# First tile of each attention in two 8-head halves, the first half beside the last pair of heads; four tiles normalised in one batch

**Profiler page.** The page is one execution under the profiler, slowest core; times in us unless marked ns, Lnnn a source line. Parts: engine busy times, 40 slices in busy tenths (PEclk is TensorE's granted clock), DMA queues, the critical chain, the costliest instruction groups (busy, mean ns, idle before and its releaser), DMA issues.

```text
span 409.9 us, 6251 instructions
## 1 busy us (share of the span) xinstructions
PE 385.1 (94%) x2052; PEld 292.1 (71%) x2052; DVE 274.3 (67%) x428; ACT 190.0 (46%) x347; POOL 97.0 (24%) x162
## 2 busy tenths in 40 slices
PE   7999999999999898799999999999869899999997
PEld 6667667767676655566678888886536565689987
DVE  0685966968769468879994322325988989857361
ACT  1466666467556632322443556554434234556130
POOL 1030505325133404211111000000253322724100
PEclk8999999999999999899999999999989999999999
DMA  7922023032130220000000445370000000000101
GB/s 256 365 45 82 26 79 104 2 102 59 43 103 18 95 95 1 0 2 0 0 0 2 114 142 153 109 303 0 0 0 2 1 0 0 0 2 2 51 2 51
DMA packets 13061, 24.72 MB, mean 60 GB/s; under 512 B 5744, under 2 KB 7920, under 8 KB 12656
## 3 DMA queue, kind: packets, MB, share of 16 engines
q1 hardware_dynamic: 11952, 24.12, 18.1%
q10 hardware_dynamic: 1088, 0.31, 0.4%
HBM read 23.38 MB, written 1.05 MB: 60 GB/s over the span
## 4 chain that ended last, share of the span: by engine, by line
PE 77%; DVE 9%; ACT 5%; issue 4%; POOL 2%; DMA 2%; ACTq 0%; DVEq 0%; POOLq 0%
PE bank L1166 30%; PE s_banks L1166 27%; PE bank L1450 3%; PE s_banks L1231 3%; DMA hcols<-in_heads_dram 2%; PE s_banks L1171 2%; PE bank L1172 2%; PE bank L1173 2%; PE bank L1171 2%; PE s_banks L1173 2%; PE s_banks L1172 2%; DVE pxm L999 2%; DVE mx L983 1%; DVE sm L990 1%; DVE sx L979 1%
## 5 line engine op out<-in xcount | busy, mean ns | idle before, releaser
L1166 PE MATMUL bank<-VW,pT 128*128 128x256 f32 (+1 forms) x256 | 61.6, 394 | 2.8 <-ACT pT L668 2.2
L1166 PE MATMUL s_banks<-AC,hT 128*128 128x512 f32 (+1 forms) x128 | 57.6, 593 | 0.4 <-DVE sx L1015 0.4
L1166 PEld LDWEIGHTS bank<-VW,pT 128*128 128x128 f32 x256 | 48.9, 197 | 12.3 <-issue 3.2
L904 DVE COPY VW<-bank 64x512 f32 (+1 forms) x32 | 21.8, 682 | 44.5 <-PE bank L1166 44.3
L668 ACT COPY pT<-bank 128x512 f32<-128x512 f32 x32 | 17.6, 588 | 68.6 <-PE bank L1450 68.6
L1166 PEld LDWEIGHTS s_banks<-AC,hT 128*128 128x128 f32 x128 | 24.1, 190 | 24.4 <-issue 23.8
L366 POOL TENSOR_TENSOR ve<-mv,eps 128x1 f32<-128x1 f32 x22 | 4.2, 193 | 149.7 <-DVE mv L791 149.7
L1166 PE MATMUL bank<-ring,vT 128*128 128x256 f32 x128 | 34.3, 390 | 2.7 <-ACT AC L565 2.7
L1166 PE MATMUL s_banks<-ctxT,ring 128*128 128x256 f32 x128 | 32.5, 379 | 0.0
L840 DVE TENSOR_TENSOR scores_sb<-s_banks,mask 128x1024 f32<-128x1024 f32 x16 | 19.5, 1217 | 18.9 <-PE s_banks L1166 18.8
L1166 PE MATMUL bank<-ctxT,ring 128*128 128x256 f32 x128 | 30.5, 381 | 0.0
(11 more groups left out here) (144 smaller groups left out, 795.9 us busy)
## 6 DMA issues: line engine op xcount, KB each, us to landing
ring<-in_heads_dram SPq DMA_DIRECT2D x32, 512.0 KB, 3.5
fc<-in_fc_dram SPq DMA_DIRECT2D x2, 1024.0 KB, 6.1
X<-in_x_tok_dram SPq DMA_DIRECT2D x1, 1024.0 KB, 10.8
out_dram<-X SPq DMA_DIRECT2D x8, 128.0 KB, 1.9
xT<-in_xT_dram SPq DMA_DIRECT2D x1, 768.0 KB, 12.3
w<-in_w_dram SPq DMA_DIRECT2D x1, 640.0 KB, 5.5
rows<-in_rows_dram SPq DMA_DIRECT2D x4, 128.0 KB, 10.2
ctxT<-in_ctxT_dram SPq DMA_DIRECT2D x1, 256.0 KB, 2.8
```

The source lines that it names most:

```text
L904: nc.vector.tensor_copy(VW[rows_to, 0::2, hp, :].rearrange("p b a d -> p b (a d)"), vw_ps(layer, w)[0:S2]).then_inc(vw_even_out, 1)
L1166: return nc.tensor.matmul(out, lhsT, rhs, start=(k == 0), stop=(k == n - 1), **kw)
```

**Timings so far.**

| what | us |
|---|---|
| median of 3 runs | 411.73 (411.49 to 413.86) |
| the profiled execution, its own time | 411.64 |
| its span | 409.9 |
| PE busy | 385.1 (94%) |
| VectorE (DVE) busy | 274.3 (67%) |
| ScalarE (ACT) busy | 190.0 (46%) |
| GpSimd (POOL) busy | 97.0 (24%) |

**Reference program.**

```python
def _cross_attention(q_in, kv_in, wq, bq, wk, bk, wv, bv, wo, bo, bias_k, bias_v):
    qh = (q_in @ wq + bq).reshape(b, q_len, H, K)          # H = 16 heads, K = 128
    kh = (kv_in @ wk + bk).reshape(b, t, H, K)             # t = 64
    vh = (kv_in @ wv + bv).reshape(b, t, H, K)
    kh = concatenate([kh, bias_k], axis=1)
    vh = concatenate([vh, bias_v], axis=1)
    weights = softmax(einsum('bqhk,bthk->bhqt', qh, kh) / sqrt(K), axis=-1)
    return einsum('bhqt,bthk->bqhk', weights, vh).reshape(b, q_len, H * K) @ wo + bo

x = L0(x, ctx)      # 32 heads of 8, 8 KV heads, mask; x = layer_norm(x + out) * gamma + beta
x = x + _cross_attention(layer_norm(x), ctx, layer 1)
x = x + _cross_attention(layer_norm(x), ctx, layer 2)
x = x + gelu(layer_norm(x) @ w_fc1 + b_fc1) @ w_fc2 + b_fc2
```

**Modification.** In `tile0` of the last tile and in the last `pair1`, the last two heads' `vw` products move behind the second half of the first tile's logits, and the first half's logits (heads 0 to 7, in a PSUM bank of their own), softmax and exponentials are placed beside the last heads' `ac` and `bqk`. The batch before the first attention has four tiles instead of two (the other two lie where `fc1` is loaded later). Tiles 2 and 3 of the second attention are normalised at the start of the `pair1` loop. Tile 7's output projection, residual and normalisation of the small-head attention, and the bias row, move into tile 0's and tile 1's part of the attention. `first_half` and `first_half_weights` are made of the same operations as before.

```diff
-BATCHES = ((0, 2), (0, HALF), (HALF, HALF))
+BATCHES = ((0, HALF), (0, HALF), (HALF, HALF))
...
+        first_sx_ps = [[s_banks[:, 0, :], s_banks[:, 1, :]], [bank6[:, :], s_banks[:, 3, :]]]
...
# ScalarE, tile0 of the last tile
                 pT0_copy(i, 1)
+                if not next_tile:
+                    act.wait_ge(ln_in, 16)
+                    act.wait_ge(hT_mm, 2)
+                    for n in range(2):
+                        hT_out_of(first_hT_ps[n], n, n, 0)
                 ac_copy(h1, bass.ds(h1, 1), w1)
...
                 else:
-                    (the same four lines of hT_out_of)
+                    first_exp(0)
                 vo0_copy(i)
...
# ScalarE, attention, first tile
                             act.wait_ge(sub_done, n + 1)
                             nc.scalar.activation(px[:, HP:], px[:, HP:], ACT.Exp, scale=SCALE1).then_inc(exp_done, 1)
+                            if layer == 0:
+                                oT0_copy(TILES - 1, last_oT0_ps)
...
# VectorE, tile0 of the last tile
                 if not next_tile:
-                    dve.wait_ge(x1_done, 2)
+                    dve.wait_ge(x1_done, HALF)
                     batch_moments(0)
                 if not (first and p == 0):
                     out0(i - 1, 1 - p)
                 if next_tile:
                     masked0(i + 1, 1 - p, 0)
+                else:
+                    batch_normal(0)
...
+                else:
+                    first_half(0)
                 bias_v_add(h1, w1, 0)
                 bias_v_add(h2, w2, 0)
-                vw_even(h2, hp, w2)
-                if not next_tile:
-                    out0(i, p)
+                if next_tile:
+                    vw_even(h2, hp, w2)
+                else:
+                    first_half_weights(0)
...
# VectorE, first_tile, behind the second half's subtraction
+                for j in range(2):
+                    vw_even(heads + j, bass.ds(HP - 1, 1), w + j, 1 if layer else 2)
                 if layer == 0:
-                    residual0(TILES - 1)
...
+                    out0(TILES - 1, 1)
...
# VectorE, attention, tile 1
                         scores_out(n, b)
-                        if layer == 0 and first and p == 1:
-                            dve.wait_ge(x1_done, TILES)
+                        if first:
+                            if layer == 0:
+                                residual0(TILES - 1, last_wo0_ps)
+                            out_bias_of(layer)
+                            if layer == 0:
+                                normal0(TILES - 1)
...
-                        if not mlp:
+                        if not mlp and not first:
                             ln_moments(tile_of(ahead), ln_of1(n + 2))
                         sums(n)
...
# VectorE, heads of layer 2
+            for p in range(2):
+                n = TILES + 2 + p
+                ln_moments(tile_of(2 + p), ln_of1(n))
+                dve.wait_ge(hT_mm, n - 1)
+                ln_normal(xn[p][:], tile_of(2 + p), ln_of1(n))
...
+            pair1(LAYERS * HP - 2, HP - 2, 0)
+            first_half(1)
+            for j in range(2):
+                bias_v_add(LAYERS * H - 2 + j, SLOTS - 2 + j, 1)
+            first_half_weights(1)
             attention(1)
...
# TensorE, tile0 of the last tile
                     s0(i + 1, 1 - p, 0)
+                else:
+                    pe.wait_ge(bqk_out, i)
+                    for n in range(2):
+                        hT_turn(first_hT_ps[n], n, n)
                 turn0(i, p, 1)
                 if not (first and p == 0):
                     wo0(i - 1)
-                ac(h1, w1)
+                if next_tile:
+                    ac(h1, w1)
+                else:
+                    ac(h1, w1)
+                    first_scores(0, 0)
                 turn0(i, p, 2)
-                vw(h1, w1)
                 if next_tile:
+                    vw(h1, w1)
                     s0(i + 1, 1 - p, 1)
                 turn0(i, p, 3)
                 ac(h2, w2)
...
                 values0(i, b)
-                vw(h2, w2)
+                if next_tile:
+                    vw(h2, w2)
...
# TensorE, first_turn_values
                 def rest():
+                    if n == 0:
+                        wo0(TILES - 1, last_wo0_ps)
+                    bias_row(n // TILES)
                     pe.wait_ge(pm_done, n + 1)
                     half_turn(n, 1)
                     hT_turn_ahead(n + 2, 0)
...
# TensorE, attention, start
-                pe.wait_ge(ac_out, heads)
+                first_scores(layer, 1)
                 if layer == 0:
                     turn_back0(TILES - 1)
-                first_scores(layer)
-                if layer == 0:
-                    turn_o0(TILES - 1, 1)
-                    wo0(TILES - 1)
-                bias_row(layer)
+                for j in range(2):
+                    vw(heads - 2 + j, SLOTS - 2 + j, 1 if layer else 2)
+                pe.wait_ge(half_pm, 2 * layer + 1)
+                pe.wait_ge(bqk_out, (layer + 1) * HP)
+                half_turn(n0, 0)
                 pair(0, first=True)
...
# TensorE, last two pairs of heads of layer 2
+                if last:
+                    for j in range(2):
+                        ac(h + j, w + j, 1)
+                    bqk(k, h, w, 1)
+                    return
                 ac(h, w, 1)
                 keys(h + 2, after, 1)
                 vw(h, w, 1)
+                if ahead:
+                    first_scores(1, 0)
```

More of the change, by code:

```diff
@@ L62, in ln_of1 @@
 def ln_of1(n):
-    return TILES + n - 2
-BATCHES = ((0, 2), (0, HALF), (HALF, HALF))
-BATCH_END = (2, 2 + HALF, 2 + 2 * HALF)
+    return TILES + n - HALF
+BATCHES = ((0, HALF), (0, HALF), (HALF, HALF))
+BATCH_END = (HALF, 2 * HALF, 3 * HALF)
 def build(nc, x_tok, xT_d, ctxT_d, mask_d, w0_d, cols0_d, rows_d, heads_d, bo_d, ln_d, fc1_d, bfc1_d, fc2_d,
@@ L146, in build @@
         pxm = sb("pxm", [P, 2, H * KEYS])
-        vo0 = over("vo0", [P, 4, P], "pxm", 0, F32)
-        vblk_now = over("vblk_now", [P, KVH, CT], "pxm", 4 * P, F32)
+        vo0 = over("vo0", [P, 4, P], "pxm", H * KEYS + HP * S2, F32)
+        vblk_now = over("vblk_now", [P, KVH, CT], "pxm", HP * KEYS, F32)
         px = pxm[:, 0, :].rearrange("p (h t) -> p h t", t=KEYS)
@@ L159, in build @@
         fc1 = sb("fc1", [P, DC, F])
+        first_xn = xn[0:2] + [over(f"first_xn{j}", [P, D], "fc1", j * D, F32) for j in range(2)]
         bfc1 = sb("bfc1", [P, FC])
@@ L187, in build @@
         wo0_ps = bank7[:, D:2 * D]
+        last_oT0_ps = s_banks[:, 3, 0:D]
+        last_wo0_ps = s_banks[:, 3, D:2 * D]
         v0_ps = bank7[:, D:D + B * KVH * HD]
@@ L466, in _ @@
                 x_plus_bias(n - 2, 0)
+            for n in range(TILES + 2, TILES + 4):
+                rstd_of(ln_of1(n), eps1[:])
             with pool.Fori(SLOTS + 1, LAYERS * SLOTS) as r:
@@ L472, in _ @@
             for n in range(TILES + 2, TILES + 6):
-                rstd_of(ln_of1(n), eps1[:])
+                if n >= TILES + 4:
+                    rstd_of(ln_of1(n), eps1[:])
                 x_plus_bias(n - 2, 1)
@@ L542, in vo0_copy, with oT0_copy @@
                 nc.scalar.copy(vo0[:], vo0_ps.rearrange("p (j t) -> p j t", j=4)).then_inc(vo0_out, 1)
-            def oT0_copy(i):
+            def oT0_copy(i, ps=oT0_ps):
                 act.wait_ge(oT0_mm, i + 1)
-                nc.scalar.copy(oT0[:], oT0_ps.rearrange("p (c t) -> p c t", c=DC)).then_inc(oT0_out, 1)
+                nc.scalar.copy(oT0[:], ps.rearrange("p (c t) -> p c t", c=DC)).then_inc(oT0_out, 1)
             def kT_copies(h, w, layer=0):
@@ L572, in bqk_copy, with first_exp @@
                     .then_inc(bqk_out, 1)
+            def first_exp(layer):
+                act.wait_ge(half_sub, layer + 1)
+                nc.scalar.activation(px[:, 0:HP], px[:, 0:HP], ACT.Exp, scale=SCALE1).then_inc(half_exp, 1)
             def vw_odd(h, hp, w, layer=0):
@@ L614, in tile0 @@
                 else:
[L615 to L618, removed]
+                    first_exp(0)
                 vo0_copy(i)
-                vw_odd(h2, hp, w2)
+                if next_tile:
+                    vw_odd(h2, hp, w2)
                 bqk_copy(i, bass.ds(h1, 2))
+                if not next_tile:
+                    vw_odd(h1, hp, w1, 2)
+                    vw_odd(h2, hp, w2, 2)
             act.wait_ge(kv_cols_done, 2)
@@ L746, in _ @@
                     pair1(2 * r + k, 2 * r + k - HP, 2 * k)
-            for k in range(2):
-                pair1(LAYERS * HP - 2 + k, HP - 2 + k, 2 * k, last=k == 1)
+            pair1(LAYERS * HP - 2, HP - 2, 0)
+            first_exp(1)
+            pair1(LAYERS * HP - 1, HP - 1, 2, last=True)
             attention(1)
@@ L820, in batch_normal @@
                         dve.wait_ge(hTm_mm, j + 1)
-                    nc.vector.tensor_scalar(xn[j][:], tile_of(first + j), mv4[:, j, 0:1], rstd4[:, j:j + 1],
```

(117 more changed lines are left out.)

44 lines of the change are left out of this document (12 added, 32 removed).

**Predicted.** PE's queue was taken to bound the kernel, busy 94% of the span, with only idle time at the two attention starts able to shrink: 411.73 - 2.0 - 2.3 = 407.4 us, 8 times in 10 between 404.3 and 411.0.

**Outcome.** Faster: a run takes 1.5% less time than it did.

| | us |
|---|---|
| before, median | 411.91 (411.49 to 413.86, 4 runs) |
| changed, median | 405.63 (404.24 to 406.03, 4 runs) |
| ratio | 0.9845, 95% interval 0.9813 to 0.9878 |
| profiled execution, its span | 405.27, 403.5 (before 411.64, 409.9) |

The page of the changed kernel: shares of the span, then the 40 slices (10.1 us each).

What follows compares the result with a forecast made beforehand.

Steps and rivals of the forecast that it cites:

- only its idle time around the two starts can shrink: TensorE around both attention starts: 4.55 us idle in the first, 5.61 us in the second, 10.2 us together.
- First attention, 2.0 us forecast: Start of the first attention: shorter waits for tile 2 and tile 1's weights, less new waits; net gain about 2.0 us.
- the 1.36 us: First attention: the tile-2 transpose's 1.36 us wait for its normalised tile goes, with four tiles in the batch.
- most of the 2.06 us: First attention: most of the 2.06 us wait for tile 1's weights goes, since the earlier softmax lets DVE start tile 1 earlier.
- 1.4 us for new waits: First attention: 1.4 us charged for the four-tile batch, tile 7's turns around one ScalarE copy, and its output copy.
- Second attention, 2.3 us forecast: Start of the second attention: about half of tile 1's weight wait and part of the other idle time go; about 2.3 us.
- half of the 3.92 us wait: Second attention: about half of PE's 3.92 us wait stays, as ScalarE's casts and GpSimd's subtractions stand nearly where they did.
- 0.7 us of the other idle time: Second attention: of the other 1.7 us of PE idle time, about 1 us stays as new short waits.
- ScalarE's casts stay ahead of tile 1's exponentials: Second attention: ScalarE's two weight casts still precede tile 1's exponentials, one reason given for about half the wait staying.
- The rival: Tile 7's work delays VectorE, GpSimd's bias addition later tiles, and the early batch stalls PE: about 413 us; no own chance.

**Why the prediction was right, and where it was off.**

**The main cause.** The changed kernel takes 405.63 us against 411.91. The spans of the two profiled executions differ by 6.40 us, and 4.54 us of that lie between tile 7's first key products and tile 7's transposes in the first attention (88.15 us before, 83.61 after). With the first tile's early half put back behind the last head, and the rest of the change kept, this stretch took 85.17 us. So 3.0 us come from the rest of the change there (the batch of four normalised tiles, tile 7's moved residual and the moved products, together) and 1.6 us from the early half. Counted from the start of that stretch, VectorE began tile 1's softmax after 29.3 us before the change, 25.1 us with only the early half put back, and 23.1 us in the changed kernel. Before, VectorE had stood 1.45 us for GpSimd's rstd of tile 2 just ahead of tile 1's softmax, and TensorE 1.36 us for tile 2 and 2.06 us for tile 1's weights; both TensorE waits are gone also with the half put back. The parts of that rest were not run apart. In the traces 1.4 of the 3.0 us is TensorE's granted clock: from tile 1's to tile 2's transposes it needed 9.72 us at a mean of 0.82 before, behind the wait of 2.06 us, and 8.33 us at 1.00 after.

**Where the bound was placed: right in the main.** The forecast said that TensorE's queue bounds the kernel, that its work stays the same and that only its idle time around the two starts can shrink. From tile 1's transposes in the second attention to the end the two traces differ by 0.01 us. But TensorE's busy time fell too, from 385.1 to 381.4 us: 1.5 us of that in the stretch of the first attention that had the lower clock, 0.7 us ahead of it, and 1.4 us before tile 7's keys, where the kernel before has a mean clock of 0.63 from 8 to 12 us (that span is only 0.52 us shorter). Time at the lower clock counts as busy, so looking only at idle time hid it.

**First attention, 2.0 us forecast, 4.54 measured: the step that failed.** The sum had the 1.36 us and most of the 2.06 us go, less 1.4 us for new waits. Both waits went, and TensorE's idle time up to tile 1's transposes fell from 5.81 to 3.33 us, so the net charge was 0.9 us (new waits of 1.14 us for the batch of four, 0.68 between two turns, 1.04 and 0.46 for weight copies, against older ones of 0.33 to 0.67). The term left out is the clock, 1.4 us. The kernel before showed it (0.83 over 9.88 us), and the forecast took tile 1's wait at its own length only. TensorE's busy time in the stretch up to tile 1's transposes is also 0.7 us lower (31.34 to 30.66), and that is not explained. The forecast also gave the wrong reason for the end of the 2.06 us wait: it named the early half, but without the early half tile 1's transposes waited for nothing either.

**Clock, tested.** VectorE reductions that nothing uses were added to the changed kernel: three ahead of tile 1's weights gave TensorE a wait of 2.31 us there, four ahead of tile 0's second half a wait of 2.24 us at the same place. Behind the first the clock stayed at full speed and the cost was the wait; behind the second eight transposes took 1.97 us instead of 1.04 and the cost was the wait and 1.3 us more. In the eight traces there are eleven such waits (2.06 to 3.92 us) at the attentions' starts, and the clock fell behind eight; behind none of the shorter ones there. At the kernel's start, behind a wait of 2.1 to 2.5 us, it fell in three of seven traces. So in these traces such a wait makes the fall possible, not certain, and what else decides it stays open. The mean granted clock over whole runs was 0.992 in 28 runs of the kernel before and 0.997 in 10 of the changed one. That agrees with fewer falls, but it counts those at the kernel's start and in the second attention too, so how often the kernel before has the 1.4 us is not shown. The Trainium skill (TensorE: Matmul & The Clock Gate, Part 1) tells of two levels, 1.2 and 2.4 GHz; the transposes, nearly twice as long (1.97 against 1.04 us), agree with them.

**Second attention, 2.3 us forecast, 1.33 measured.** The forecast's own terms add up to more than its 2.3: half of the 3.92 us wait and 0.7 us of the other idle time are 2.7 us. The gain was near that where no weight transfer was late: in the kernel with the early half put back in the first attention alone, the stretch from tile 7's transposes there to tile 1's in the second attention took 83.06 us against 85.59 before the change, 2.5 us less. It comes from two places. The early half gave 1.3 us (put back behind the last head in the second attention alone, it cost that much, as waits of 0.60 and 0.77 us). The wait for tile 1's weights fell from 3.92 to 2.74 us with or without the early half. The likely reason is that tiles 2 and 3 are normalised ahead, so GpSimd has no rstd to make (0.7 us) between its two subtractions: the second of them starts 2.9 us after tile 2's logits start, instead of 4.0 us, while the first starts at the same place; this is read from the traces and was not run alone. The forecast had half of the 3.92 us go; 30% went, and not by the earlier softmax. That ScalarE's casts stay ahead of tile 1's exponentials, and that VectorE's operation meets GpSimd's subtraction again, was right: tile 1's weights took 3.01 us. GpSimd's subtraction ended at 296.53 and VectorE's operation at 297.61, 1.1 us later, where it takes 1.2 us alone. The Trainium skill (SBUF — State Buffer, Who interferes with whom) has it that a VectorE operation with two SBUF inputs and a GpSimd operation that reads SBUF contend for a port pair that only one of them can hold. The trace agrees: VectorE's operation took its 1.1 us only behind the end of GpSimd's.

**What the forecast did not see: a late transfer.** On VectorE the normalisations of the second attention's tiles 2 and 3 stand ahead of layer 2's head loop and its next bias addition, behind which a weight buffer is loaded again. TensorE waited 0.92 us for a transfer in the first trace of the changed kernel, and the stretch up to the second attention's tile 1 was 1.2 us longer there than in a trace without such a wait. With the normalisations behind the loop no product waited, but in two kernels that kept them ahead none waited either, and the medians (405.04 against 405.63 and 405.15 us) do not tell the two orders apart. That this order makes the transfer late is not shown.

**The rival** (slower, about 413 us: VectorE pushed behind and later tiles delayed by GpSimd's bias addition) did not come. GpSimd's bias addition did delay VectorE's addition of tile 0's output by 0.83 us, at 163.80, but tile 2's transposes waited for nothing. With the early half put back behind the last head VectorE had less lead, the delay was 1.35 us, and tile 2's transposes waited 0.61 us: the rival's mechanism is there, and small.

**The total.** 407.4 us was forecast, with 404.3 to 411.0 as range, and 405.63 us measured. The first attention gave 2.5 us more than forecast, the second 1.0 us less, so part of the nearness is luck: two errors that offset each other.

**What to carry to other kernels.**

Price a wait of the engine that bounds the kernel with what follows it: look at the granted clock of the window behind it, and count the slower stretch too, unless another engine sets the pace there. When work is pulled ahead on a helper engine, ask which buffers its next instruction frees. And compare stages between marks in two traces: here nearly unchanged code ahead of the change varied by 2 us, as much as an experiment's effect, and the slow ones were those with the lower clock (0.79 from 12 to 20 us).

**What the hardware showed that was not expected.**

Waits of 2.24 and 2.31 us at the same place, in nearly the same program, were followed once by eight transposes at the lower clock (1.97 us) and once by none (1.09 us). Near the kernel's start the same wait of 2.1 to 2.5 us was followed by a stretch at a mean clock of 0.79 in three of seven traces, and those three reached the same mark 1.2 to 2.2 us later than the other four. A fall of the clock behind the second attention's wait cost nothing (9.90 us to the next transposes with it, 9.88 without), since VectorE's chain took as long.
